# An idle-time identity turn ahead of each layer, one buffer for the shifted half, and no norm past the last feed-forward group

**Profiler page.** One profiled execution on the slowest core, in us unless ns is written; L12 is line 12 of the kernel. 1 busy time (PEld: TensorE's weight loads), 2 busy tenths in 40 slices (PEclk: granted clock), 3 DMA queues, 4 the chain that ended last, 5 costly groups with the idle time before them and its releaser, 6 DMA issues.

```text
span 1612.4 us, 34824 instructions
## 1 busy us (share of the span) xinstructions
PE 1505.1 (93%) x9859; PEld 1204.0 (75%) x9859; DVE 1165.4 (72%) x3485; ACT 1009.4 (63%) x2564; POOL 704.5 (44%) x782
## 2 busy tenths in 40 slices
PE   8899992999999999979999959999999999799996
PEld 6467871688787888858888837878787887688885
DVE  6762785888888888875656568888888888666664
ACT  5123574677777777755454538777777778345553
POOL 4013255555555555532222255555555554244442
PEclk9999996999999999999999979999999999899998
DMA  5003134000000000002000020000000000000101
GB/s 174 1 1 110 50 113 126 4 6 6 5 5 5 5 5 5 5 8 87 8 14 7 13 63 5 6 5 5 5 5 5 5 5 7 30 27 27 52 26 52
DMA packets 57513, 43.92 MB, mean 27 GB/s; under 512 B 13214, under 2 KB 55386, under 8 KB 57442
## 3 DMA queue, kind: packets, MB, share of 16 engines
q1 hardware_dynamic: 57442, 43.07, 8.8%
HBM read 26.24 MB, written 8.39 MB: 21 GB/s over the span
## 4 chain that ended last, share of the span: by engine, by line
PE 77%; DVE 9%; ACT 5%; issue 4%; POOL 2%; DVEq 1%; ACTq 1%; DMA 0%; POOLq 0%; SPq 0%; PEldq 0%
PE bank L1770 8%; PE bank L1856 8%; PE bank L1783 7%; PE bank L1824 7%; PE bank L1698 6%; PE bank L1699 5%; PE bank L1700 5%; PE bank L1722 4%; PE bank L1921 3%; PE bank L1922 3%; PE bank L1923 3%; PE bank L1582 2%; PE bank L1936 2%; PE bank L1938 2%; PE bank L1937 2%
## 5 line engine op out<-in xcount | busy, mean ns | idle before, releaser
L771 POOL TENSOR_TENSOR rnorm<-sumsq,neg_half 128x8 f32<-128x8 f32 x128 | 211.0, 1649 | 204.2 <-DVE sumsq L2355 204.2
L1180 ACT ACTIVATE prob<-prob,neg_max 128x256 f32<-128x256 f32 x512 | 253.4, 500 | 1.5 <-DVE neg_max L2436 1.5
L785 POOL TENSOR_TENSOR qk_cos<-qk_cos,qk_sin 128x512 f32<-128x512 f32 x128 | 163.6, 1278 | 132.7 <-DVE qk_cos L2318 131.9
L1698 PE MATMUL bank<-wqkv_hi,hT_hi 128*128 128x512 f32 x384 | 176.9, 461 | 2.9 <-DVE hT_lo L2304 1.9
L1700 PE MATMUL bank<-wqkv_hi,hT_lo 128*128 128x512 f32 x384 | 154.0, 401 | 0.0
L1699 PE MATMUL bank<-wqkv_lo,hT_hi 128*128 128x512 f32 x384 | 153.9, 401 | 0.0
L1921 PE MATMUL bank<-h_hi,w_hi 128*128 128x512 f32 (+1 forms) x352 | 143.2, 407 | 10.3 <-POOL h_lo L826 10.3
L1312 ACT ACTIVATE act_hi<-act_full 128x512 fp32r<-128x512 f32 x96 | 60.9, 634 | 140.5 <-DVE act_full L2622 140.5
L1770 PE MATMUL bank<-kT,qT 64*128 64x256 f32 x1024 | 146.1, 404 | 2.0 <-DVE neg_max L2436 2.0
L1211 ACT ACTIVATE pT<-bank 128x512 f32<-128x512 f32 x256 | 144.5, 591 | 1.9 <-PE bank L1856 1.8
L1923 PE MATMUL bank<-h_lo,w_hi 128*128 128x512 f32 (+1 forms) x352 | 140.9, 400 | 0.0
(11 more groups left out here) (270 smaller groups left out, 3721.2 us busy)
## 6 DMA issues: line engine op xcount, KB each, us to landing
x_sb<-in_L_attn_hidden_states SPq DMA_DIRECT2D x8, 512.0 KB, 7.1
x_in<-in_L_attn_hidden_states SPq DMA_DIRECT2D x8, 512.0 KB, 4.5
x_scratch<-x_in SPq DMA_DIRECT2D x8, 512.0 KB, 3.0
f_x<-x_scratch SPq DMA_DIRECT2D x8, 512.0 KB, 4.1
out<-f_y SPq DMA_DIRECT2D x8, 512.0 KB, 3.0
raw<-in_L_ffn_w SPq DMA_DIRECT2D x6, 640.0 KB
hs_attn<-x_sb SPq DMA_DIRECT2D x16, 224.0 KB
hs_ffn<-x_sb SPq DMA_DIRECT2D x64, 56.0 KB, 2.0
```

The costliest lines, as they stand in the source:

```text
L771: pool.tensor_tensor(rnorm[:, part * HEADS:(part + 1) * HEADS], sumsq[:, which * HEADS:(which + 1) * HEADS], neg_half[:, 0:HEADS], ALU.pow ...
L1180: act.activation(prob[:, h], prob[:, h], ACT.Exp, bias=neg_max[:, h:h + 1], scale=-1.0, accum_out=psums[:, h:h + 1]).then_inc(exped, 1)
L1698: pe.matmul(bank[:, to], hT_hi[:, c], wqkv_hi[:, c, cols], start=(c == 0), stop=False)
```

**Starting point.**

| what | us |
|---|---|
| time, median of 3 runs (lowest, highest) | 1615.21 (1614.42, 1616.76) |
| time of the profiled execution | 1614.17 |
| span of the profiled execution | 1612.4 |
| PE busy | 1505.1 (93% of the span) |
| DVE busy | 1165.4 (72%) |
| ACT busy | 1009.4 (63%) |
| POOL busy | 704.5 (44%) |
| granted clock, mean | 0.971 |

**Task.**

```python
def _layer(x, wqkv, qs, ksc, wo, lg, lb, w1, b1, w2, b2):
    h = shift_token(x)                    # second half of the features comes from the token before
    q, k, v = jnp.split(h @ wqkv, 3, axis=-1)          # 8 heads of 64
    q, k = l2norm(q) * qs, l2norm(k) * ksc
    q, k = rotary_xpos(q, k)              # cos, sin tables by position, times a scale
    o = local_attention(q, k, v)          # windows of 128, each sees itself and the one before
    x = x + o @ wo
    h = shift_token(x)
    mu, var = h.mean(-1, keepdims=True), h.var(-1, keepdims=True)
    h = (h - mu) / jnp.sqrt(var + 1e-05) * lg + lb
    a, g = jnp.split(h @ w1 + b1, 2, axis=-1)
    return x + (a * jax.nn.gelu(g, approximate=False)) @ w2 + b2
...
def local_attention(q, k, v):
    sim = jnp.einsum('bhwid,bhwjd->bhwij', bq * 8.0, bk)      # 128 queries x 256 keys, depth 64
    attn = jax.nn.softmax(where(mask, -max, sim), axis=-1)
    return jnp.einsum('bhwij,bhwjd->bhwid', attn, bv)
...
for l in range(2):
    x = _layer(x, ...)
```

**Patch.** Four things differ. TensorE turns the identity 72 times (first layer) and 56 times (second) after it has passed the meeting point and before it arrives at the next one, behind which the attention begins. One buffer `hs` takes the place of `hs_attn` and `hs_ffn`, with one semaphore; the sine operands of the first layer get a tile of their own. The last feed-forward group of a layer is taken out of the loop, on every engine, and computes no norm for a group after it. The tiles `qT` and `kT` are declared float32r, as are two new ones, `qT_lo` and `kT_lo`; of these only `kT_lo` is ever written (zeros), and neither is read.

```diff
-MADE = 24
+MADE = 23
+GAP_TURNS = (72, 56)
...
-        hs_attn = place("hs_attn", [P, NB + B, P])
-        hs_ffn = place("hs_ffn", [P, NB + B, P])
+        hs = place("hs", [P, NB + B, P])
+        qT_lo = place("qT_lo", [P, HEADS // 2, P], F32R)
+        kT_lo = place("kT_lo", [P, HEADS // 2, 2, P], F32R)
+        sin_0 = place("sin_0", [P, 2, BPB * 32])
+        place("spare", [P, 10 * P])
...
-        qT = place("qT", [P, HEADS // 2, P])
-        kT = place("kT", [P, HEADS // 2, 2, P])
+        qT = place("qT", [P, HEADS // 2, P], F32R)
+        kT = place("kT", [P, HEADS // 2, 2, P], F32R)
...
+        def more(g):
+
+            return type(g) is not int or g + 1 < NG
...
-            return pT[:] if lay else hs_ffn[:, 1:9, :].rearrange("p (a s) n -> p a (s n)", a=2)
+            return pT[:] if lay else sin_0[:]
...
             pool.wait_ge(tok_ps, 2 * B)
             settle(pool)
-            pool.memset(hs_attn[:], 0.0).then_inc(sc_made, 1)
-            pool.memset(hs_ffn[:], 0.0).then_inc(sc_made, 1)
+            pool.memset(hs[:], 0.0).then_inc(sc_made, 1)
...
-                act.activation(kT[:, :, 1], zero[:, 0:1, None].broadcast_to([P, HEADS // 2, P]), ACT.Copy).then_inc(kv_zero, 1)
+                for k in (kT, kT_lo):
+                    act.activation(k[:, :, 1], zero[:, 0:1, None].broadcast_to([P, HEADS // 2, P]), ACT.Copy).then_inc(kv_zero, 1)
...
             for lay in range(DEPTH):
+                keep_warm(GAP_TURNS[lay])
                 end_phase(pe, 3 + 2 * lay)
...
                     for j in range(FC):
                         up(k, j, i, first)
-                        if j == 3:
+                        if j == 3 and more(u * 2 + i):
                             turn_norm(n + 1)
...
-                with pe.Fori(0, NG // 2 - 1) as u:
+                with pe.Fori(0, NG // 2 - 2) as u:
                     for i in range(2):
                         group(u + 1, i, False)
+                for i in range(2):
+                    group(NG // 2 - 1, i, False)
```

More of the change, by code:

```diff
@@ L232, in build @@
         xr_sb = place("xr_sb", [P, DC, B, RATIO, NCOMP])
-        assert base[0] <= hs_at + 8 * (NB + B) * P
+        assert base[0] <= hs_at + 4 * ((NB + B) * P + (HEADS // 2) * 3 * P + 2 * BPB * 32 + 10 * P)
         sel_m = raw[:].rearrange("p a n -> p (a n)")[:, 0:B * BPB * P].rearrange("p (b c n) -> p b c n", b=B, c=BPB)
@@ L269, in sin_operand, with moved_in @@
         def sin_operand(lay):
-            return pT[:] if lay else hs_ffn[:, 1:9, :].rearrange("p (a s) n -> p a (s n)", a=2)
+            return pT[:] if lay else sin_0[:]
+        def moved_in(lay):
+            return 48 * (NG + (NB + NG) * lay)
         def settle(eng):
@@ L388, in build @@
         qT_ready = sem("qT_ready")
+        kT_lo_ready = sem("kT_lo_ready")
+        qT_lo_ready = sem("qT_lo_ready")
         v_ready = sem("v_ready")
@@ L402, in build @@
         x_attn = sem("x_attn")
-        hs_ffn_moved = sem("hs_ffn_moved")
         n_stats = sem("n_stats")
@@ L421, in build @@
         x_ffn = sem("x_ffn")
-        hs_attn_moved = sem("hs_attn_moved")
         small_loaded = sem("small_loaded")
@@ L527, in move_group @@
                 sp.wait_ge(x_made, GB * (g + 1))
-                shift_down(hs_attn, g * GB + g // GPB, x_sb[:, g * GB:(g + 1) * GB, P:D], GB, hs_moved)
+                shift_down(hs, g * GB + g // GPB, x_sb[:, g * GB:(g + 1) * GB, P:D], GB, hs_moved)
             def next_x0(g):
@@ L567, in _ @@
                         sp.wait_ge(x_attn, 1 + lay * NB + t + 1)
-                        shift_down(hs_ffn, t + t // BPB, x_sb[:, bass.ds(t, 1), P:D], 1, hs_ffn_moved)
+                        shift_down(hs, t + t // BPB, x_sb[:, bass.ds(t, 1), P:D], 1, hs_moved)
                     if first == 0:
-                        sp.wait_ge(hs_ffn_moved, 48 * (NB * lay + GB))
+                        sp.wait_ge(hs_moved, moved_in(lay) + 48 * GB)
                         settle(sp)
-                sp.wait_ge(hs_ffn_moved, 48 * NB * (lay + 1))
+                sp.wait_ge(hs_moved, moved_in(lay) + 48 * NB)
                 settle(sp)
@@ L585, in _ @@
                         sp.wait_ge(x_ffn, 1 + (lay * NG + g + 1) * 2)
-                        shift_down(hs_attn, g * GB + g // GPB, x_sb[:, bass.ds(g * GB, GB), P:D], GB, hs_attn_moved)
-                    sp.wait_ge(hs_attn_moved, 48 * NG * (lay + 1))
+                        shift_down(hs, g * GB + g // GPB, x_sb[:, bass.ds(g * GB, GB), P:D], GB, hs_moved)
+                    sp.wait_ge(hs_moved, moved_in(lay + 1))
                     settle(sp)
@@ L667, in _ @@
             pool.tensor_copy(mask_even[:, 1], mask_tab[:, 1]).then_inc(sc_made, 1)
-            pool.wait_ge(sc_made, MADE - 2)
+            pool.wait_ge(sc_made, MADE - 1)
             pool.sem_inc(consts_ready, 1)
@@ L758, in stage_h @@
                     pool.tensor_copy(h_in[:, 0], x_sb[:, b, 0:P]).then_inc(h_staged, 1)
-                    pool.tensor_copy(h_in[:, 1], hs_attn[:, b + b // BPB, :]).then_inc(h_staged, 1)
+                    pool.tensor_copy(h_in[:, 1], hs[:, b + b // BPB, :]).then_inc(h_staged, 1)
                 def root(b, which, part):
@@ L826, in norm_lo @@
                         pool.tensor_tensor(h_lo[:, half, c], h_full[:, c], h_hi[:, half, c], ALU.subtract).then_inc(nT_lo, 1)
-                n0 = lay * (NG + 1)
+                n0 = lay * NG
                 def norm_scales(n):
@@ L868, in group @@
                                        b2_sb[:, None, :].broadcast_to([P, GB, D]), ALU.add).then_inc(b2_added, 1)
-                    norm_scales(n0 + g + 1)
+                    if more(g):
+                        norm_scales(n0 + g + 1)
                     if before:
                         last_root(g - 1, 1 - i)
-                    norm_lo(n0 + g + 1, 1 - i)
+                    if more(g):
+                        norm_lo(n0 + g + 1, 1 - i)
                     if before:
@@ L878, in _ @@
                 group(0, 1, False, last)
-                with pool.Fori(0, NG // 2 - 1) as u:
+                with pool.Fori(0, NG // 2 - 2) as u:
                     for i in range(2):
                         group(u + 1, i, False, last)
+                for i in range(2):
+                    group(NG // 2 - 1, i, False, last)
                 if not last:
@@ L1281, in norm_apply @@
                         t = g * GB + b
-                        for c, src in enumerate((x_sb[:, t, 0:P], hs_ffn[:, t + t // BPB, :])):
+                        for c, src in enumerate((x_sb[:, t, 0:P], hs[:, t + t // BPB, :])):
                             act.activation(hn[:, b, c * P:(c + 1) * P], src, ACT.Identity, bias=n_shift[:, b:b + 1],
@@ L1312, in group @@
                         act.activation(act_hi[0:w, j % 3], act_full[0:w, j % 2], ACT.Copy).then_inc(act_hi_ready, 1)
-                        if j == 1:
-                            norm_apply(n0 + g + 1, (g + 1) % NG)
-                        if j == 3:
+                        if j == 1 and more(g):
+                            norm_apply(n0 + g + 1, g + 1)
+                        if j == 3 and more(g):
                             norm_hi(n0 + g + 1, 1 - i)
@@ L1327, in _ @@
                 group(0, 1, False, last)
-                with act.Fori(0, NG // 2 - 1) as u:
+                with act.Fori(0, NG // 2 - 2) as u:
                     for i in range(2):
                         group(u + 1, i, False, last)
+                for i in range(2):
+                    group(NG // 2 - 1, i, False, last)
                 if not last:
@@ L2530, in norm_stats @@
                         dve.bn_stats(bst[:, b, 0], x_sb[:, t, 0:P]).then_inc(n_stats, 1)
-                        dve.bn_stats(bst[:, b, 1], hs_ffn[:, t + t // BPB, :]).then_inc(n_stats, 1)
+                        dve.bn_stats(bst[:, b, 1], hs[:, t + t // BPB, :]).then_inc(n_stats, 1)
                     dve.wait_ge(n_stats, 2 * GB * (n + 1))
@@ L2555, in first_apply @@
                     for b in range(GB):
-                        for c, src in enumerate((x_sb[:, b, 0:P], hs_ffn[:, b, :])):
+                        for c, src in enumerate((x_sb[:, b, 0:P], hs[:, b, :])):
                             dve.tensor_scalar(hn[:, b, c * P:(c + 1) * P], src, mv[:, b, 0:1], rstd[:, b:b + 1],
@@ L2567, in _ @@
                 step(NB + 1, 1)
-                dve.wait_ge(hs_ffn_moved, 48 * (NB * lay + GB))
+                dve.wait_ge(hs_moved, moved_in(lay) + 48 * GB)
                 settle(dve)
@@ L2627, in group @@
                         dve.tensor_tensor(act_lo[0:w, j % 3], act_full[0:w, j % 2], act_hi[0:w, j % 3], ALU.subtract).then_inc(act_lo_ready, 1)
-                        if j == 0:
+                        if j == 0 and more(g):
                             if first:
-                                dve.wait_ge(hs_ffn_moved, 48 * NB * (lay + 1))
-                            norm_stats(n, (g + 1) % NG)
```

(6 more changed lines are left out.)

**After the run.** New time over old: 0.9638, so faster.

| what | before | changed |
|---|---|---|
| time, median (lowest, highest), 4 runs each on the chip of the comparison | 1614.82 us (1613.72, 1616.76) | 1556.41 us (1555.80, 1556.91) |
| ratio | | 0.9638, 95% interval 0.9623 to 0.9654 |
| span of the profiled execution | 1612.4 us | 1555.0 us |

The account below looks back on a forecast made before the run. TensorE was taken to bound the attention, busy 199.79 of 200 us. From 1615 us, 60 for the scores, 5 for the identity turns and 2 for the dropped norm came off, giving 1548 us, range 1522 to 1585.

Parts of the forecast that it names:

- The main cause: Attention scores: the largest effect comes from qT and kT now being float32r, counted as 60 us at the end.
- What bounds the kernel: First layer's attention: TensorE sets the limit, busy 199.79 of 200 us, against DVE 164 and ACT 157.
- The score calls: Score products in attention: each call falls from 1.13 to 0.5 us, 80 us less on TensorE over 128 calls.
- What reaches the end: Attention blocks of about 13.1 us: 60 of 80 us saved, since waits on VectorE appear as blocks near 12 us.
- The turns of the identity: Gaps ahead of both attentions: turns remove the half-clock stretch behind, 2 to 3 us a layer, 5 in all.
- The dropped norm: End of each layer's feed-forward part: eight turns on TensorE fall away, 1 us a layer, 2 in all.
- The rival: Attention: new TensorE waits draw its clock to 0.8 or less over some 800 us, near 1690 us; chance of slower 0.03.

**Why the prediction was right, and which terms were off.**

**The main cause.** The kernel is 58.4 us faster (1614.8 to 1556.4) because the score products read float32r tiles. With nothing but the declarations of `qT` and `kT` changed, the kernel before took 1561.3 us instead of 1614.1, 52.8 less; with everything else of the change and float32 tiles it took 1607.1, 7.0 less. The prediction had put the effect there, and not in the three things that the change is named for, from one observation: the score calls are untouched, but their element type is declared elsewhere.

**What bounds the kernel.** The prediction said that TensorE sets the pace of the attention, busy 199.79 of 200 us. It does, and it still nearly does: 336.5 of 340 us busy after the change. The busy time hides part of the waits, though: a row of eight turns that took 1.04 us busy before takes 1.19 to 1.39 now, with the same work.

**The score calls.** Predicted: from 1.13 to 0.5 us, 80 us less on TensorE in 128 calls. Measured from start to next start: 1.06 us to 0.43 in the first call of a block, the 0.63 that was predicted, and 1.07 to 0.55 in the second, where by the profile the products behind it wait 0.12 us for ScalarE. Together that is 1.15 us a block and 74 us in 64 blocks. The factor for the call is 2.5 (1.06 to 0.43). The Trainium skill, "FP8 and Floating Point Precision", section TensorE Precision Notes, says that a true float32 product takes four passes through the array. For a product that fills all 128 rows this trace nearly agrees: with 256 columns it takes 0.43 us in float32 and 0.12 us in float32r, a factor of 3.7. This is read from the kernel before, from the four float32 products of the output projection (eight records of 0.38 us each, 1.89 us busy together, so 0.216 us apart, and two to a product) and from float32r products of the feed-forward part:

```profile
450.39 1.89 PE L1783 MATMUL bank<-wo_sb,oT 128*128 128x256 f32 x8
...
1592.19 0.28 PE L1936 MATMUL bank<-w_hi,act_hi 128*128 128x256 f32 x1
...
1592.30 0.28 PE L1937 MATMUL bank<-w_lo,act_hi 128*128 128x256 f32 x1
```

The score products fill 64 rows each and start in pairs, one on either half, 0.006 us apart or less. Four of them took 1.06 us in float32, where four of the output projection take 1.73, so the float32 pairs overlapped. In float32r four took 0.43, close to four times 0.12, so those pairs gained next to nothing from lying side by side.

**What reaches the end.** Predicted: 60 of 80 us, as VectorE, busy for 82%, would make TensorE wait once the block, put at 13.1 us, neared 12. Measured: 52.8 us with the type alone, and a block of 13.28 us that became 12.39 in the whole change. The waits did come, and came to 7 us more than predicted; this is the term that was mis-sized. The largest is in one call, 0.20 us a block or 12 us in all, where four turns of the probabilities go to the PSUM bank that still holds output rows which VectorE has to add first. With 0.1 to 0.3 us less work for VectorE ahead of that addition, and TensorE's work the same, that call came back to 0.84 us from 1.00 and the kernel took 1546.4 us. The wait for ScalarE behind the second score call is next, 0.12 us a block; no run tried it alone. A further part brings nothing where the two pipelines fill and drain: with the type alone the two attentions became about 52 us shorter, and some 51 of these lie in the 56 steady periods.

**The turns of the identity.** Predicted: 5 us in two layers, as turns in the gap ahead of an attention keep the clock from falling behind it. Without the turns the changed kernel took 1558.5 us, 2.1 more, which the intervals do not separate; by the traces they give 2.3 us in the first layer and nothing in the second. This is the step that failed in its mechanism: the half-clock stretch was for the most part not removed but moved. In the first layer the mean granted clock over the 30 us behind the gap rose only from 0.84 to 0.89. The projections right behind the gap ran at full clock, reached the next wait earlier (2.08 us instead of 1.23), and the six after it ran at half clock (0.52 in the window behind the wait). In the second layer the turns ended 1.7 us before the attention began, the projections at 912.4 us were at half clock all the same, and the mean over 30 us was 0.83 with and without the turns.

**The dropped norm.** Predicted: 2 us, the eight turns on TensorE that end the unread norm of each layer. The feed-forward parts became 1.0 and 0.9 us shorter, as that says, though no run dropped the norm alone. The tail behind the last of them became 1.9 us shorter, which was not foreseen; since the tail, 20.9 us before, stayed at 20.6 when only the element type was changed and fell to 19.1 with everything but that, it belongs to the named parts. Which of them shortens it was not tried apart. That the named parts came to 7.0 us together, as the 5 and 2 predicted, is luck: with float32 scores their trace shows the two attentions only 0.9 us shorter, the feed-forward parts 1.7, the tail 1.9, and the first attention starting 1.3 earlier. On top of the element type they brought 4.9 us (1561.3 to 1556.4).

**The rival.** A clock drawn down inside the attention by new waits, with a time near 1690 us, did not come: the granted clock was 1.00 from 300 to 640 us. The sum of 1548 us came out 8 us low: 7 from the scores and 3 from the turns, less 2 for the tail that nobody had counted.

**What to carry to other kernels.**

Read a change for the element types of tiles whose uses it leaves alone: here two declarations were worth 52.8 us and all that the change was named for 7.0. When TensorE sets the pace, take the gain of a cheaper product from start to next start, and then look for the semaphore with the least slack behind it; here it was that of a PSUM bank that two stages share. When a wait is to be sized, take its average over all blocks: two blocks in a row showed 0.14 and 0.35 us here, the mean over 60 was 0.20. Before filling a gap with turns of an identity, look for the next wait: here one came 4 us behind the end of the first gap, and the turns brought about 2 us in all.

**What was not expected of the hardware.**

- Four score products of 64 rows and 256 columns, in pairs on the two halves of the array, took 1.06 us in float32 and 0.43 us in float32r. Four products of 256 columns over all 128 rows take 1.73 us in float32 and 0.47 in float32r (0.43 and 0.12 each). So pairing saved 0.7 us with float32 and next to nothing with float32r.
- The turns of the identity did not all run at full clock themselves. In the first layer 27 of the 72 lie 0.21 us apart, at half clock, and the others 0.11; in the second layer 15 of the 56 lie 0.21 apart, and the last 33, until 909.4 us, 0.11 (granted clock 1.00 from 905.5 us on). The pair of turns at 911.07 took 0.41 us, as at full clock, and the projection at 912.40 ran at half clock (0.63 us per product of 512 columns instead of 0.40). In the 3 us between the end of the turns and that projection TensorE had done only the pair.
- A multiplication of 128 x 32 beside one of 128 x 256 on VectorE took 0.50 us together in one block and 0.73 us in the next, although the shapes were the same.
